# Two PSUM banks go back from the score ring to the side ring at phase 20 instead of late in phase 22

## The edit

One constant changes: the (phase, key tile) at which the wide ring ends. The planner runs anew with it, so the order of instructions can change from there on. While the ring is wide, `up`, `kv` and `qproj` products take a pair of the score ring; while it is narrow they take a side bank, unless the maxima are behind.

```diff
-WIDE = (15, 8), (22, KT - 4)
+WIDE = (15, 8), (20, 0)
```

## What the kernel has to compute

```python
# q, k, v: per layer projections of layernorm(x) and of ctx, split into 16 heads of 8
scores = jnp.einsum('bhqd,bhkd->bhqk', q, k) / jnp.sqrt(8)
attn = jax.nn.softmax(scores, axis=-1)      # layer 2: jax.nn.sigmoid(scores)
x = x + merge(jnp.einsum('bhqk,bhkd->bhqd', attn, v)) @ Wo.T + bo
...
# layer 2, experts
for e in range(E):
    h = jax.nn.gelu(x_flat @ expert_up[e].T, approximate=False)
    output = output + comb[:, e:e + 1] * (h @ expert_down[e].T)
```

## The kernel as it stood

| what | value |
|---|---|
| median of three runs | 4386.78 us |
| the profiled execution's own time | 4390.38 us |
| its span in the profile | 4388.7 us |
| TensorE busy | 4072.2 us (93%) |
| ScalarE busy | 3859.5 us (88%) |
| VectorE busy | 2842.1 us (65%) |
| mean granted TensorE clock | 0.963 |
| TensorE's share of the chain that ended last | 58% |
| reductions into `mpart` between 2700 and 3120 us | 21, the first at 3076.2 us, the last at 3118.7 us |

### Its profile

One profiled execution on the slowest core, in us unless ns is written; L12 is line 12 of the kernel. 1 busy time (PEld: TensorE's weight loads), 2 busy tenths in 40 slices (PEclk: granted clock), 3 DMA queues, 4 the chain that ended last, 5 costly groups with the idle time before them and its releaser, 6 DMA issues.

```text
span 4388.7 us, 69705 instructions
## 1 busy us (share of the span) xinstructions
PE 4072.2 (93%) x26742; PEld 975.0 (22%) x26742; DVE 2842.1 (65%) x5746; ACT 3859.5 (88%) x4328; POOL 819.4 (19%) x705
## 2 busy tenths in 40 slices
PE   8899999999999999999999999899999999999996
PEld 3122222222222222222212222222122221222212
DVE  6889887888977788677503232110685768988813
ACT  3699998999988989898998888889999888999993
POOL 3000003221033211333321111111001110021222
PEclk7699999999999999999999999999999999999998
DMA  5211011100011110111102121110011100010001
GB/s 145 62 29 35 25 31 42 30 18 15 12 47 41 29 30 25 49 35 35 36 16 64 41 64 37 50 41 25 12 29 30 29 15 13 15 35 24 9 6 54
DMA packets 124486, 151.35 MB, mean 34 GB/s; under 512 B 29272, under 2 KB 76384, under 8 KB 124080
## 3 DMA queue, kind: packets, MB, share of 16 engines
q1 hardware_dynamic: 123424, 146.41, 12.6%
q10 hardware_dynamic: 720, 0.40, 0.0%
HBM read 123.21 MB, written 23.51 MB: 33 GB/s over the span
## 4 chain that ended last, share of the span: by engine, by line
PE 58%; ACT 18%; DVE 13%; issue 4%; DMA 1%; SPq 1%; POOL 0%; ACTq 0%; POOLq 0%; DVEq 0%
PE av L1282 24%; ACT prob L1443 14%; PE scores L1272 12%; DVE mpart L1554 9%; PE side L1304 8%; PE scores L1382 5%; PE side L1400 4%; DVE above L1558 2%; PE side L1382 2%; PE scores L1295 1%; ACT above L1451 1%; PE side L1272 1%; DMA cwb<-weights 1%; PE scores L1420 1%; PE scores L1424 0%
## 5 line engine op out<-in xcount | busy, mean ns | idle before, releaser
L1443 ACT ACTIVATE prob<-scores 128x1024 f32<-128x1024 f32 x2999 | 2908.5, 1034 | 180.6 <-PE scores L1272 104.1
L1554 DVE TENSOR_REDUCE mpart<-side 128x1 f32<-128x512 f32 (+1 forms) x3456 | 2077.4, 655 | 451.6 <-PE side L1304 441.5
L1282 PE MATMUL av<-prob,VB 128*9 128x512 f32 x6528 | 873.6, 608 | 0.7 <-ACT prob L1443 0.5
L1282 PE MATMUL av<-prob,VA 128*9 128x512 f32 x6528 | 864.2, 602 | 1.2 <-ACT oS L1461 0.4
L1304 PE MATMUL side<-KA,QP 32*128 32x512 f16 (+1 forms) x2112 | 596.4, 394 | 62.8 <-DVE mpart L1554 39.7
L1272 PE MATMUL scores<-QP,KA 32*128 32x512 f16 x2998 | 577.0, 391 | 46.6 <-ACT prob L1443 30.3
L1272 PE MATMUL scores<-QP,KB 32*128 32x512 f16 x3000 | 573.6, 386 | 33.0 <-ACT prob L1443 19.9
L1558 DVE CUSTOM_DVE_ANT_0 above<-side,above 128x512 f32<-128x512 f32 x768 | 503.6, 687 | 154.0 <-PE side L1304 137.2
L1304 PE MATMUL side<-KB,QP 32*128 32x512 f16 (+1 forms) x2112 | 541.7, 380 | 59.3 <-DVE mpart L1554 32.6
L1451 ACT ACTIVATE above<-scores 128x1024 f32<-128x1024 f32 x383 | 394.4, 1030 | 70.5 <-DVE mpart L1558 41.9
L1272 PEld LDWEIGHTS scores<-QP,KB 32*128 32x128 f16 x3000 | 139.2, 91 | 808.1 <-ACT prob L1443 688.9
(11 more groups left out here) (216 smaller groups left out, 2674.0 us busy)
## 6 DMA issues: line engine op xcount, KB each, us to landing
cwb<-weights SPq DMA_DIRECT2D x80, 256.0 KB, 3.8
KA<-kstacks SPq DMA_DIRECT2D x384, 48.0 KB
KB<-kstacks SPq DMA_DIRECT2D x384, 48.0 KB
Fin<-in_Fin SPq DMA_DIRECT2D x64, 256.0 KB, 2.7
kstacks<-hi SPq DMA_DIRECT2D x100, 128.0 KB, 2.4
ctxc<-in_ctxT SPq DMA_DIRECT2D x36, 256.0 KB, 3.1
hT<-in_mask SPq DMA_DIRECT2D x16, 400.2 KB, 3.5
kstacks<-lo SPq DMA_DIRECT2D x50, 128.0 KB, 2.6
```

Of the source, the lines that this page charges most:

```text
L1282: last = pe.matmul(AV[ROWS * h:ROWS * h + VC, :], V[l % 2][:, kt, g * HG + h, :], prob[:, (e + h // 2) % RING, (h % 2) * QB:(h % 2) * QB + ...
L1443: act.activation(prob[:, e % RING, :], pair.rearrange("p a b -> p (a b)"), ACT.Exp if softmax(l) else ACT.Sigmoid, scale=SCALE).then_inc(s ...
L1554: dve.tensor_reduce(part, bank, AX.X, ALU.max).then_inc(sem["red"], 1)
```

## Timing with the edit

The edit hardly moved the run time (-0.15%).

The changed kernel takes 4382.82 us, the median of 20 runs (4377.71 to 4387.40); the kernel before took 4388.62 us in 20 runs (4384.06 to 4397.61). The ratio is 0.9985 with a 95% interval of 0.9978 to 0.9992, so the change makes the kernel 0.15% faster, about 6 us. A ratio in this document is an estimate from all runs and can differ in the fourth decimal from the quotient of the two medians beside it.

What follows compares the result with a forecast made beforehand. It took TensorE as tightest in phases 20 to 22, with ScalarE nearly full: 18 us lost on score halves less 7 us for earlier maxima, net 11 us slower, 4398 us, range 4376 to 4422.

Steps and rivals of the forecast that it cites:

- TensorE is the tightest engine there: Phases 20 to 22: TensorE is the tightest engine, busy 44.6 of 50 us, with ScalarE at 45.8.
- nearly all of it for an av product: Phases 20 to 22: in 300 us ScalarE waits about 33 us ahead of 254 exponentials, nearly all for an av product.
- Each of 306 score halves loses 0.06 us, 18 us in all: Phases 20 to 22: with two score pairs instead of three, each of 306 halves loses 0.06 us, 18 us.
- The up products "no longer hold a pair": Phases 20 to 22: experts' up products take single side banks instead of a pair, returning part of the loss; no size given.
- Earlier maxima give back 7 us: Some 40 to 60 reductions for phase 24's maxima move from phase 23 into phase 22, giving 7 us back.
- The rival of the prediction: Single side bank holds back down products and maxima; narrow ring costs nothing, about 4374 us; over 0.2% faster given 0.18.

## Afterwards

### Why the prediction missed

The prediction was 4398 us, 11 us slower, in a range of 4376 to 4422 us. The range holds the measured 4382.82 us, but the kernel became faster, so the direction was wrong, and that the time fell inside the range is luck.

**The main cause.** What made the kernel faster is that the `up` products of the expert layer behind unit 4 left the ring of score pairs. While the ring is wide (three pairs of banks) an up product takes its turn between two scores. When ScalarE spends 6.3 us on two gelus and two table loads, no pair comes free, the scores stop, and the up products stop behind them. In the kernel before, TensorE stood idle 5.5 us behind the first such block and ScalarE then waited 3.1 us; after the change four up products and a chunk of keys and values ran in that time, and TensorE waited 0.39 us. The other three gelu blocks of this expert layer matter less: products of the down projection, on a side bank, were due there, and TensorE waited at most 1.9 us before and up to 2.1 us after. With the third pair kept as before and the up products alone moved to the one side bank, phases 20 to 22 took 351.2 us instead of 364.3 us and the whole kernel 4370.18 us against 4392.51 us (ratio 0.9948, 0.9935 to 0.9960). The two profiled executions differ by 21.3 us: 16.1 us between the ends of phases 19 and 25, 1.6 us behind them, and 3.6 us ahead of phase 20, where TensorE's order is the same and the difference is not the edit's. That the blocks are what it hangs on: the ring made narrow in phases 20 and 21 alone, with the maxima where they stood, won 7.0 us in these two phases; in kernels that leave out the gelu of layer 2, it won nothing (234.3 us narrow, 233.1 us wide). No run kept the narrow ring and left the up products in it, so that their share in the change itself, with the ring narrow, is inferred.

**TensorE is the tightest engine there: only just, and not by the row cited.** In that row ScalarE is the busier, 45.8 of 50 us against 44.6. Over phases 20 to 22 TensorE was busy for 333.7 us and ScalarE for 327.2. TensorE was still idle for 30.6 us there, 12.5 us of it in five waits of over 0.7 us, and for 18.6 us after the change. The waits of ScalarE were taken from a total, "nearly all of it for an av product"; single waits of 3.1 us behind the gelu block were not looked at. The Trainium skill, PSUM — Partial Sum Buffer, section "Engine vs sequencer instructions", has it that matmuls start and complete in program order; the trace agrees, as no product stands in the 5.5 us behind a score whose pair is not free.

**Each of 306 score halves loses 0.06 us, 18 us in all: real, but too large.** This is the loss that was expected because two pairs keep ScalarE less well fed. TensorE's busy time rose by 10.5 us over the three phases, 2.1 us of it for more products. Against the kernel with the ring wide and the up products on the side, the changed kernel took 362.8 - 351.2 = 11.5 us more: 3.3 us in phases 20 and 21, and 8.2 us in phase 22, where it also has 14 more reductions. With the ring narrow in phases 20 and 21 alone these two took 2.1 us more, about 0.01 us for each of 204 halves. So the cost is at most 11.5 us with the moved reductions in it, and not 18.

**The up products "no longer hold a pair": named, and left out of the sum.** This is the step that failed. It stood in one sentence as a part that is returned, with no time, while the only credit in the sum was 7 us for the maxima. With the ring kept wide it was worth 13.1 us in phases 20 to 22 by itself.

**Earlier maxima give back 7 us: wrong.** The prediction had 40 to 60 reductions of the maxima move from phase 23 into phase 22. It was 14 (43 before the end of phase 22 without the change, 57 with it), and phase 23 did as many as before. The maxima did not start earlier either: they need the queries of phase 24, the expert layer ended later, and the first reduction came at 3088.90 us instead of 3076.23 us; with three side banks they then went faster. With the ring narrow in phase 22 alone, phase 22 grew by 2.4 us, phases 22 to 25 took 519.2 us against 519.8 us, and the kernel did not change (ratio 1.0003, 0.9994 to 1.0012). With the change itself these four phases took 521.7 us. VectorE does more in phase 22 (42.5 us busy instead of 34.3), but TensorE had only 7.0 us of idle time there before, so the time is paid where the reductions are moved to.

**The rival of the prediction, faster if the single side bank holds things back, 4374 us.** It gave two reasons: the one side bank holds back the down products and the maxima, and the earlier maxima carry into phase 24. It had the side that came out, but the runs bear out neither. With all up products of this expert layer put on that one bank besides the down products, phases 20 to 22 took 351.2 us, less than the 362.8 us with three side banks and a narrow ring. Phase 24 did become 5.0 us shorter (134.8 to 129.8 us), but phases 22 to 25 as a whole 1.9 us longer.

In sum, the trace to the end of phase 25, counted from the end of phase 19, has 766.9 us before and 763.1 us after: 13.1 us won by where the up products go, 11.5 us given back over phases 20 to 22 by two score pairs in place of three and by the reductions placed in phase 22, and 2.3 us won behind them, which is about what single executions differ by in those phases. How the gain divides between the waits and the granted clock that rises with them stays open, and so does the exact share of the first gelu block: with the ring narrow around the first one only, a new wait of 4.79 us at the return to three pairs took the gain away.

### What to carry to other kernels

When products of two kinds take turns in one ring of buffers, the ring's order ties them together: a long pause of the consumer of one kind stops the other as well. The pause costs most where no other work is due that goes round the ring. Before a ring is made larger or smaller, look for the longest instructions of the engine that empties it, and see in the timeline what the feeding engine could have done meanwhile; give work that does not need that engine a buffer of its own, even a single one. A resize that also changes which ring a product uses is two changes, and is tested as two.

### What the runs showed that was not expected

- One side bank, emptied by VectorE in 0.69 us per copy, was enough for the up products of one expert layer: TensorE waited 0.78 us per product under the gelus, and the kernel was still 22 us faster.
- Taking the gelus of layer 2 out altogether (4360.86 us against 4387.32 us) is worth about 26 us, hardly more than the 22 us won by keeping them and letting the up products of one unit run beneath; the intervals of the two ratios, 0.9920 to 0.9947 and 0.9935 to 0.9960, overlap.
- Giving banks back to the score ring in the middle of an expert layer cost a wait of 4.79 us of ScalarE, nearly as much as the 5.5 us of TensorE that it was meant to avoid.
- The maxima began 12.7 us later with more side banks, and yet 14 more of their reductions were done before phase 22 ended.
- Phases with the same instruction order differed by up to 7 us from one execution to another (phase 12: 148.5 to 155.4 us), while others repeated within 0.1 us (phase 17: 115.39 or 115.40 us in every trace). Effects of a few microseconds are better read in the steady phases than in the total.
